# Value bias folded into the output bias, the last value tile evicted by ScalarE, chunks rounded two tiles earlier, and the experts' weights loaded in two parts

## The chip, the core and the metric

One core of one Trainium2 chip runs the whole program. The metric is the device time in microseconds (us). TensorE (PE) does the matrix products, VectorE (DVE), ScalarE (ACT) and GpSimd (POOL) the elementwise work, and SyncE (SP) issues most of the transfers.

## What is computed

A gated cross-attention layer, then a layer with eight experts of which each token uses one. x is 32 batches of 100 tokens by 256; the context is 32 batches of 1444 positions by 256; there are 16 heads of 16.

```python
q, k, v = proj(layernorm(x), Wq, bq), proj(ctx, Wk, bk), proj(ctx, Wv, bv)      # per head
scores = clip(q @ k.T / sqrt(16), -50, 50);  masked positions become -50
probs = softmax(scores);  probs = probs / (probs.sum(-1) + 1e-8)
delta = clip(rs, 0, 0.3) * ((probs @ v) @ Wo.T + bo)
x = x + tanh(g_xattn) * (layernorm(delta) * gamma + beta)
h = layernorm(x);  expert, weight = the largest router logit of a token, and its softmax share of the top two
x = x + tanh(g_ffn) * weight * (silu(h @ gate_e.T) * (h @ up_e.T)) @ down_e.T
```

## The kernel before, in words

**Opening.** x is normalised, transposed and multiplied by Wq in five blocks of 640 tokens. Products that need more than one pass's precision are made of three: each operand is split into a rounded part (hi) and what is left (lo), and TensorE adds hi·hi, hi·lo and lo·hi. The transfers of the parameters are issued by ScalarE's queue (lines 1097 to 1105, the last eight being Wo in pieces of 16 rows) and by SyncE's.

**Attention.** A batch's 1444 positions are four chunks of 361; a chunk is three tiles of 120, 120 and 121 positions. `g` counts chunks through all batches (128), `u` the 12 tiles of a batch, `v = u % 3` the tile's place in its chunk. For each tile TensorE makes the scores of all 16 heads (`scores`, L1324, 24 products), ScalarE takes the exponential of four PSUM banks at once (`expo`, L1156), VectorE clips it in place (`clip`, L784), and TensorE multiplies it with the values (`weigh_values`, L1345). The scores of the next tile may begin only when the exponential has read the banks. The values of a chunk's tiles are all used in its third tile's turn, one chunk's tile late: at `v == 2` TensorE works off tiles `u-3`, `u-2`, `u-1`.

Beside this, the keys and values of the next chunk are made. The chunk comes by a transfer into one single buffer, `at_raw` (`load_chunk`, L422), which waits until the chunk before it is split. ScalarE rounds it to `at_p` (`split_hi`, L1144), VectorE subtracts (`split_lo`, L736). At `v == 0` TensorE projects the keys in two halves, into PSUM banks 0 and 1; VectorE takes the first half out (`keys_first`, L742 and L744), ScalarE and VectorE the second (`keys_hi`, L1138; `keys_second`, L750). At `v == 1` TensorE writes the values of tiles 0 and 1 to bank 0, when `keys_first` is through with it, and those of tile 2 to bank 1. VectorE adds the value bias while it takes them out: `value_pair` (L765) and `value_last` (L777).

**Side work.** A batch's finished context is gathered, transposed, divided by its denominators, multiplied by Wo (`project_ctx`, L1371), and the bias is added (`keep_delta`, L828) in the next batch's turn; its layer norms, residual and routing follow one batch later. GpSimd takes the roots of the two variances (L577, L583), splits the queries of the batch after next (`stage_q`, L521 to L527), and writes the token's record to memory (`scatter`, L597). VectorE copies the split queries to their place when a batch's last scores are done (`place_q`, L757).

**Order.** Nothing is scheduled by a planner. Each engine has its program written out; batches 0, 1 and 31 are unrolled, 2 to 30 are a loop. An engine works strictly in the order written, and every wait is on a counter. In `attend`, the text of each engine names what is done in tile u.

**Experts' weights.** Before batch 1's chunks SyncE issues 33 transfers (L454), once GpSimd has cleared a buffer (`clear_weights`, L556): eight pieces of the gate and up matrices (352 KB each), and 25 of the down matrix. GpSimd waits for all 33 and splits them into hi and lo (L562, L564), half before `stage_q(2)` and half after it.

The last part, from about 1320 us on, sorts the tokens by expert and runs the expert layer over 32 tiles of 128 tokens.

## Time and profile before

| | |
|---|---|
| median of 3 runs | 1445.54 us (1444.71 to 1447.08) |
| the profiled execution | 1443.04 us |
| its span in the trace | 1441.3 us |
| TensorE busy | 1352.4 us (94%) |
| TensorE weight loads busy | 1220.0 us (85%) |
| VectorE busy | 1210.9 us (84%) |
| ScalarE busy | 911.4 us (63%) |
| GpSimd busy | 439.9 us (31%) |
| moved by transfers | 105.6 MB, 73 GB/s on average |

The first 60 us are the opening, batches 0 and 1 last until 150 us, the loop until about 1285 us, batch 31 until about 1320 us, and the expert layer takes the rest. A trace line gives the start in us from the span's start, the duration, the engine, the line of the kernel, what is written and read, and in brackets how long the engine had been idle and who ended that.

### The profile page before, as it was taken

What the parts mean: (1) busy time and instruction counts of PE and PEld (TensorE: products, weight loads), DVE (VectorE), ACT (ScalarE), POOL (GpSimd) and SP (SyncE); (2) the same over time, 40 slices, a digit from 0 to 9 for tenths busy, and PEclk for the clock granted to TensorE, in tenths of its full rate; (3) what the DMA queues carried; (4) which work ended last, traced back from release to release, by engine and by line L of the source; (5) the groups of instructions that cost most, each with busy time, mean ns of one, the idle gap of its engine ahead of it and who ended that gap; (6) DMA issues with size and microseconds to landing.
All of it is one profiled execution on the core that took longest, in us unless ns stands there. A gap on an engine that the chain in (4) does not pass through costs nothing.

```text
span 1441.3 us, 65219 instructions
## 1 busy us (share of the span) xinstructions
PE 1352.4 (94%) x26484; PEld 1220.0 (85%) x26484; DVE 1210.9 (84%) x2527; ACT 911.4 (63%) x918; POOL 439.9 (31%) x552
## 2 busy tenths in 40 slices
PE   4979999999999999999999999999999999997587
PEld 3878888888888888888888888888888888886486
DVE  6558888888888898998888888898889889887455
ACT  1545666666666666666666666666666666664354
POOL 3349232222222222222222222222222222211255
PEclk9989999999999999999999999999999999998699
DMA  6152222222122222222222112222222222210231
GB/s 186 42 163 73 69 72 76 75 67 66 49 75 76 76 66 73 76 63 76 76 67 75 57 56 76 76 73 68 75 76 64 76 76 66 75 52 5 59 98 62
DMA packets 72241, 105.60 MB, mean 73 GB/s; under 512 B 6966, under 2 KB 52513, under 8 KB 72194
## 3 DMA queue, kind: packets, MB, share of 16 engines
q1 hardware_dynamic: 66914, 97.52, 22.5%
q0 software_dynamic: 3584, 6.62, 1.4%
q10 hardware_dynamic: 1696, 0.80, 0.2%
q8 instruction: 33, 0.54, 0.2%
q14 instruction: 14, 0.11, 0.0%
HBM read 64.23 MB, written 41.60 MB: 73 GB/s over the span
## 4 chain that ended last, share of the span: by engine, by line
PE 65%; DVE 14%; issue 10%; ACT 4%; SPq 2%; POOL 2%; DMA 1%; DVEq 1%; ACTq 0%; POOLq 0%
PE ps L1251 36%; PE ps L1324 16%; PE ps L1345 10%; ACT ex L1156 4%; DVE ex L784 3%; DVE at_p L736 3%; DVE v_last L777 2%; DVE qbd L757 1%; POOL out L639 1%; SPq L454 1%; DVE rec L862 1%; DVE st_d L832 1%; DVE dlt L828 1%; DMA mask_i<-mask_t 1%; PE ps L1360 1%
## 5 line engine op out<-in xcount | busy, mean ns | idle before, releaser
L1156 ACT ACTIVATE ex<-ps,m_bias,m_scale 120x1600 f32<-120x1600 f32 (+1 forms) x384 | 647.9, 1687 | 306.3 <-PE ps L1324 306.3
L784 DVE TENSOR_SCALAR ex<-ex 120x1600 f32<-120x1600 f32 (+1 forms) x384 | 419.8, 1093 | 13.2 <-ACT ex L1156 7.5
L1324 PE MATMUL ps<-qbd,kt_p 32*120 32x200 f32 (+1 forms) x9216 | 341.6, 278 | 19.6 <-ACT ex L1156 11.7
L1324 PEld LDWEIGHTS ps<-qbd,kt_p 32*120 32x120 f32 (+1 forms) x9216 | 274.6, 180 | 92.3 <-ACT ex L1156 38.6
L1251 PE MATMUL ps<-wv_p,at_p 128*120 128x256 f32 (+1 forms) x2304 | 322.0, 289 | 2.5 <-DVE kt_p L744 2.5
L1251 PE MATMUL ps<-at_p,wk_p 128*128 128x362 f32 x1536 | 307.2, 343 | 0.0
L1251 PEld LDWEIGHTS ps<-wv_p,at_p 128*120 128x120 f32 (+1 forms) x2304 | 284.4, 182 | 18.6 <-DVE kt_p L744 3.0
L1251 PEld LDWEIGHTS ps<-at_p,wk_p 128*128 128x128 f32 x1536 | 252.3, 191 | 13.3 <-issue 0.4
L597 POOL DMA_INDIRECT rec_d<-rec,slot_u x32 | 37.6, 1175 | 690.8 <-DVE slot_u L915 638.6
L1345 PE MATMUL ps<-ex,v_pair 120*17 120x100 f32 x8192 | 205.3, 249 | 2.5
L1345 PEld LDWEIGHTS ps<-ex,v_pair 120*17 120x17 f32 x8192 | 178.8, 98 | 9.8 <-DVE ex L784 9.3
L736 DVE TENSOR_TENSOR at_p<-at_raw,at_p 128x722 fp32r<-128x722 f32 x126 | 121.7, 966 | 4.6 <-ACT at_p L1144 4.6
L765 DVE TENSOR_TENSOR v_pair<-ps,bv_sb 120x512 f32<-120x512 f32 x128 | 88.5, 692 | 41.6 <-PE ps L1251 36.2
L742 DVE TENSOR_SCALAR kt_p<-ps,bk_sb 128x362 fp32r<-128x362 f32 x128 | 75.5, 590 | 48.4 <-PE ps L1251 48.4
L1345 PE MATMUL ps<-ex,v_last 121*17 121x100 f32 x4096 | 113.2, 251 | 2.1 <-DVE ex L784 2.1
L1138 ACT ACTIVATE kt_p<-ps,bk_sb 128x362 fp32r<-128x362 f32 x128 | 72.2, 564 | 66.6 <-PE ps L1251 66.6
L1144 ACT CAST at_p<-at_raw 128x722 fp32r<-128x722 f32 x126 | 98.4, 781 | 5.8 <-DMA at_raw<-ctx_t 5.8
L1345 PEld LDWEIGHTS ps<-ex,v_last 121*17 121x17 f32 x4096 | 83.2, 97 | 15.4 <-DVE ex L784 2.3
L744 DVE SCALAR_TENSOR_TENSOR kt_p<-ps,bk_sb,kt_p 128x362 fp32r<-128x362 f32 x128 | 76.2, 595 | 4.5
L750 DVE SCALAR_TENSOR_TENSOR kt_p<-ps,bk_sb,kt_p 128x362 fp32r<-128x362 f32 x128 | 75.6, 591 | 0.7 <-ACT kt_p L1138 0.7
L525 POOL TENSOR_TENSOR qraw<-qc,head_mask 128x200 f32<-128x200 f32 x64 | 65.5, 1024 | 0.0
L521 POOL TENSOR_TENSOR qst<-qc,head_mask 128x200 fp32r<-128x200 f32 x64 | 59.2, 925 | 11.8 <-DVE qbd L757 11.8
(162 smaller groups left out, 1249.3 us busy)
## 6 DMA issues: line engine op xcount, KB each, us to landing
at_raw<-ctx_t SPq DMA_DIRECT2D x128, 361.0 KB, 3.0
rec_d<-zeros SPq DMA_DIRECT2D x32, 1040.0 KB, 5.7
recs<-rec_d SPq DMA_DIRECT2D x32, 130.0 KB, 2.1
x_all<-x SPq DMA_DIRECT2D x5, 640.0 KB, 12.5
x_in<-x SPq DMA_DIRECT2D x32, 100.0 KB
w_gu<-w_ffn SPq DMA_DIRECT2D x8, 352.0 KB, 6.3
rec_d<-rec,slot_u POOLq DMA_INDIRECT x32, 2.9
out<-y_out,dest POOLq DMA_INDIRECT x32, 2.5
```

Of the source, the lines that this page charges most:

```text
L736: dve.tensor_tensor(at_p[:, s, 1, :, 0:CHUNK], at_raw[:], at_p[:, s, 0, :, 0:CHUNK].bitcast(F32), ALU.subtract).then_inc(at_lo, 1)
L742: dve.tensor_scalar(hi, kps(0), bk_sb[:, 0:1], None, ALU.add).then_inc(k_hi0, 1)
L744: dve.scalar_tensor_tensor(out=lo, in0=kps(0), scalar=bk_sb[:, 0:1], in1=hi.bitcast(F32), op0=ALU.add, op1=ALU.subtract).then_inc(k_ready, 1)
L750: dve.scalar_tensor_tensor(out=lo, in0=kps(1), scalar=bk_sb[:, 1:2], in1=hi.bitcast(F32), op0=ALU.add, op1=ALU.subtract).then_inc(k_ready, 1)
L765: dve.tensor_tensor(v_pair[0:n, c % 2, :, :, 0:HD], ps[0:n, 0, 0:2 * D].rearrange("p (t h d) -> p t h d", t=2, h=H), bv_sb[0:n].rearrange( ...
L784: dve.tensor_scalar(e, e, EXP_LO, EXP_HI, ALU.max, ALU.min).then_inc(clipped, 1)
L1138: ac.activation(kt_p[:, 0, c % 2, 1], kps(1), ACT.Identity, bias=bk_sb[:, 1:2]).then_inc(k_hi1, 1)
L1144: ac.copy(at_p[:, s, 0, :, 0:CHUNK], at_raw[:]).then_inc(at_hi, 1)
L1156: ac.activation(ex[0:n, u % NE], sps[0:n], ACT.Exp, bias=column(m_bias, n, t, g), scale=column(m_scale, n, t, g)).then_inc(exped, 1)
L1251: last = pe.matmul(dst, lhs(a, k), rhs(b, k), start=q == 0, stop=q == len(todo) - 1)
L1324: last = pe.matmul(sps[0:n, i, m * HR * S:(m + 1) * HR * S], kt_p[rows, x_, c % 2, m, o:o + n], qbd[rows, y, m].rearrange("p h s -> p (h s ...
L1345: last = pe.matmul(ctx_ps(half)[32 * j:32 * j + VW, s * S:(s + 1) * S], vals, ex[0:n, u % NE, i, col:col + S], start=u % HALF == 0 and s = ...
```

## The change

Five things are done.

1. The value bias is no longer added to the values. Since the probabilities of a row sum to S/(S(1+1e-8)), a bias on all values adds Wo · bv/(1+1e-8) to the output. This vector is made once, in batch 0: VectorE spreads bv (`spread_value_bias`), TensorE multiplies by Wo (`project_bias`, four products at tile 10) and VectorE adds it to bo (`keep_bias`). `value_pair` becomes a plain copy.
2. `value_last` moves from VectorE to ScalarE, at the same tile (`v == 1`). `keep_delta` moves from the end of tile 10 on VectorE behind a wait for it.
3. `split_hi` moves on ScalarE from the tile `v == 1` to `v == 2`, and takes the chunk after the one it took (g + 3 in place of g + 2); `split_lo` moves on VectorE from `v == 2` to the next chunk's `v == 0`. A chunk is so split two tiles earlier than before.
4. Of the 33 weight transfers the eight of gate and up are issued before chunk 3 of batch 0 is loaded, and the 25 of the down matrix behind the four chunk loads of batch 1, in sevens and sixes. GpSimd waits for the two kinds apart.
5. Wo's eight transfers go from ScalarE's queue to SyncE's, with 16 small ones for bv behind them in pairs; the transfer that spread bv over 128 partitions goes.

```diff
             load_chunk(0, 0)
             load_rows(0)
             load_rows(B - 1)
+            for j in range(G):
+                for x_ in range(HR):
+                    n, at = (G * x_ + j) * HD, j * RT + x_ * HD
+                    sp.dma_start(wo_sb[at:at + HD], wo[n:n + HD]).then_inc(wo_loaded, 16)
+                    for m in range(KC):
+                        sp.dma_start(bv_col[at:at + HD, m:m + 1], bv.rearrange("(n o) -> n o", o=1)[m * P + n:m * P + n + HD]
+                                     ).then_inc(bv_loaded, 16)
             zero_rows(0)
-            for c in range(1, CPB):
+            for c in range(1, CPB - 1):
                 sp.wait_ge(at_lo, c)
                 load_chunk(0, c)
...
-            for k in range(SPLITS):
-                for lo, hi, at, n, src in sources(k):
-                    sp.dma_start(piece(k)[1][lo:hi, at:at + n].bitcast(F32), src).then_inc(w_loaded, 16)
+            for k in range(NGU):
+                load_part(k, sources(k)[0])
+            sp.wait_ge(at_lo, CPB - 1)
+            load_chunk(0, CPB - 1)
+            later = [(k, part) for k in range(NGU, SPLITS) for part in sources(k)]
 
             def batch_loads(b):
                 zero_rows(b)
                 for c in range(CPB):
                     sp.wait_ge(at_lo, b * CPB + c)
                     load_chunk(b, c)
+                    if isinstance(b, int) and b == 1:
+                        for k, part in later[c::CPB]:
+                            load_part(k, part)
...
             def split_weights(some):
-                pool.wait_ge(w_loaded, 16 * NWLOAD)
+                if NGU in some:
+                    pool.wait_ge(down_loaded, 16 * NDOWN)
+                else:
+                    pool.wait_ge(up_loaded, 16 * NGU)
...
-                dve.tensor_tensor(v_pair[0:n, c % 2, :, :, 0:HD],
-                                  ps[0:n, 0, 0:2 * D].rearrange("p (t h d) -> p t h d", t=2, h=H),
-                                  bv_sb[0:n].rearrange("p (h d) -> p h d", h=H).unsqueeze(1
-                                                                                       ).to_broadcast([n, 2, H, HD]),
-                                  ALU.add).then_inc(v_ready, 2)
+                dve.tensor_copy(v_pair[0:n, c % 2, :, :, 0:HD],
+                                ps[0:n, 0, 0:2 * D].rearrange("p (t h d) -> p t h d", t=2, h=H)
+                                ).then_inc(v_pair_ready, 1)
+            def spread_value_bias():
+                dve.wait_ge(bv_loaded, 16 * KC * G * HR)
+                dve.tensor_scalar(cn[:], bv_col[:].unsqueeze(2).to_broadcast([P, KC, P]), 1.0 / (1.0 + EPS_PROBS), None,
+                                  ALU.mult).then_inc(bv_spread, 1)
+            def keep_bias():
+                dve.wait_ge(bias_projected, 1)
+                dve.wait_ge(v_last_ready, CPB + 1)
+                dve.tensor_tensor(bo_sb[:], ps[:, 1, SIDE:SIDE + D], bo_sb[:], ALU.add).then_inc(bias_kept, 1)
...
-                    if v == 2 and after_next:
+                    if v == 0 and after_next:
                         split_lo(g + 2, c)
...
-                    if v == 1 and more:
-                        value_last(g + 1, c + 1)
-                    if u == UPB - 2 and p is not None:
-                        keep_delta(p)
+                    if u == UPB - 2:
+                        if p is None:
+                            keep_bias()
+                        else:
+                            if more:
+                                dve.wait_ge(v_last_ready, g + 2)
+                            keep_delta(p)
...
+            def value_last(g, c):
+                t = NKT - 1
+                ac.wait_ge(v_projected, g * NKT + NKT)
+                if not (isinstance(g, int) and g < NV):
+                    ac.wait_ge(pv_done, (g - NV) * UPC + NKT)
+                n = KEYS[t]
+                ac.copy(v_last[0:n, c % NV, :, 0:HD], vps(t)[0:n].rearrange("p (h d) -> p h d", h=H)
+                        ).then_inc(v_last_ready, 1)
...
-                    if v == 1 and not (last_batch and c >= CPB - 2):
-                        split_hi(g + 2, c)
+                    if v == 1 and not (last_batch and c == CPB - 1):
+                        value_last(g + 1, c + 1)
+                    if v == 2 and not (last_batch and c >= CPB - 3):
+                        split_hi(g + 3, c + 1)
...
             keys_hi(0, 0)
+            value_last(0, 0)
+            split_hi(2, 0)
...
+                        if u == 10 and p is None:
+                            project_bias(ps[:, 1, SIDE:SIDE + D])
```

How the rows move. **ScalarE, in the loop**, tiles 1 to 3 of a batch (`ex` is the exponential, `at_p` the rounding of a chunk, `kt_p` keys, `xn` the normalised residual). Before:

```order
L1156 ACTIVATE ex<-ps,m_bias,m_scale 120x1600
L1142 ISA
L1144 CAST at_p<-at_raw 128x2x361
L1152 REGISTER_ALU
L1154 REGISTER_ALU
L1156 ISA
L1156 ACTIVATE ex<-ps,m_bias,m_scale 121x1600
L1166 REGISTER_ALU
L365 REGISTER_ALU
L1169 ACTIVATE xn<-rec 100x256
```

Now:

```order
L1187 ACTIVATE ex<-ps,m_bias,m_scale 120x1600
L1164 REGISTER_ALU
L1166 ISA
L1168 COPY v_last<-ps 121x16x16
L1183 REGISTER_ALU
L1185 REGISTER_ALU
L1187 ISA
L1187 ACTIVATE ex<-ps,m_bias,m_scale 121x1600
L1173 ISA
L1174 ISA
L1175 CAST at_p<-at_raw 128x2x361
```

The rounding has gone behind the third exponential of the chunk, and the eviction of the last value tile stands in its old place.

**VectorE, in the loop**, from the copy-out of the value pair in tile 1 to the keys of tile 3. Before:

```order
L765 TENSOR_TENSOR v_pair<-ps,bv_sb 120x32x16
L781 REGISTER_ALU
L784 TENSOR_SCALAR ex<-ex 120x1600
L773 REGISTER_ALU
L775 ISA
L777 TENSOR_TENSOR v_last<-ps,bv_sb 121x16x16
L736 TENSOR_TENSOR at_p<-at_raw,at_p 128x2x361
L862 SCALAR_TENSOR_TENSOR rec<-mv_x,root_x 100x1
L864 COPY rec<-root_x 100x1
L781 REGISTER_ALU
L784 TENSOR_SCALAR ex<-ex 121x1600
L788 ISA
```

Now:

```order
L790 COPY v_pair<-ps 120x32x16
L805 REGISTER_ALU
L808 TENSOR_SCALAR ex<-ex 120x1600
L886 SCALAR_TENSOR_TENSOR rec<-mv_x,root_x 100x1
L888 COPY rec<-root_x 100x1
L805 REGISTER_ALU
L808 TENSOR_SCALAR ex<-ex 121x1600
L761 TENSOR_TENSOR at_p<-at_raw,at_p 128x2x361
L812 ISA
L814 TENSOR_TENSOR cb<-ps,cb 128x4x100
L766 ISA
L767 TENSOR_SCALAR kt_p<-ps,bk_sb 128x362
```

`v_last` is gone, and the subtraction `at_p` stands behind the clip of the chunk's last tile, ahead of the next keys.

**SyncE**, from the second chunk of batch 0 on. Before, all the weights follow chunk 3, and batch 1's first chunk comes after them (22 more rows of L454 stand where the rows break off):

```order
L422 DMA at_raw<-ctx_t 128x722 x3
L454 DMA w_gu<-w_ffn 128x704 x8
L454 DMA w_da<-w_ffn 128x256
L454 DMA w_da<-w_ffn 80x256
L454 DMA w_da<-w_ffn 48x256
```

Now:

```order
L428 DMA at_raw<-ctx_t 128x722 x2
L467 DMA w_gu<-w_ffn 128x704 x8
L428 DMA at_raw<-ctx_t 128x722
L442 DMA rec_d<-zeros 128x8x260
L428 DMA at_raw<-ctx_t 128x722
L467 DMA w_da<-w_ffn 128x256
L467 DMA w_da<-w_ffn 96x256
L467 DMA w_da<-w_ffn 64x256
L467 DMA w_da<-w_ffn 32x256
L467 DMA w_db<-w_ffn 48x256 x3
```

Chunk 3 now stands behind the eight large pieces.

## Rows read from the trace of the kernel before

**Rows 1.** Stretches: us, busy us of PE, PEld, DVE, ACT, POOL, clock, DMA share, GB/s
```profile
60.00:150.00 90.00, 79.07 (x1540) 71.29 (x1544) 63.83 (x89) 51.08 (x42) 54.71 (x42) 0.92 0.35 103
...
160.00:1280.00 1120.00, 1107.44 (x23046) 995.51 (x23043) 1001.54 (x2039) 759.25 (x688) 300.31 (x367) 1.00 0.23 71
```

**Rows 2.** Timeline of TensorE: scores of a loop batch's tiles 0, 2, 3, 4
```profile
424.31 0.71 PEld L1324 LDWEIGHTS ps<-qbd,kt_p 32*120 32x120 f32 x24 [0.37 <-DVE qbd L757]
...
430.44 0.89 PE L1324 MATMUL ps<-qbd,kt_p 32*121 32x200 f32 x24
...
433.73 0.88 PE L1324 MATMUL ps<-qbd,kt_p 32*120 32x200 f32 x24
...
437.02 0.88 PE L1324 MATMUL ps<-qbd,kt_p 32*120 32x200 f32 x24 [0.20 <-ACT ex L1156]
```

**Rows 3.** The same stretch: GpSimd's root, VectorE's clip, GpSimd's split, ScalarE's xn
```profile
430.19 0.55 POOL L583 TENSOR_TENSOR root_x<-wide_x,minus_half 100x1 f32<-100x1 f32 x1
...
430.63 2.23 DVE L784 TENSOR_SCALAR ex<-ex 120x1600 f32<-120x1600 f32 x1
...
431.41 0.61 POOL L525 TENSOR_TENSOR qraw<-qc,head_mask 128x200 f32<-128x200 f32 x1
...
434.79 0.61 ACT L1169 ACTIVATE xn<-rec 100x256 f32<-100x256 f32 x1 [1.49 <-DVE rec L864]
```

**Rows 4.** Timeline of batch 30, tiles 2, 3 and 4, TensorE and VectorE
```profile
1291.15 0.89 PE L1324 MATMUL ps<-qbd,kt_p 32*121 32x200 f32 x24
...
1291.21 0.98 DVE L784 TENSOR_SCALAR ex<-ex 120x1600 f32<-120x1600 f32 x1
...
1294.15 0.71 PEld L1324 LDWEIGHTS ps<-qbd,kt_p 32*120 32x120 f32 x24 [0.16 <-issue]
...
1297.15 0.88 PE L1324 MATMUL ps<-qbd,kt_p 32*120 32x200 f32 x24
```

**Rows 5.** The stretch of rows 2: VectorE's residual and keys, TensorE's values
```profile
426.19 0.48 DVE L849 SCALAR_TENSOR_TENSOR rec<-zed,root_d,x_in 100x256 f32<-100x256 f32 x1 [0.62 <-DVE zed L839]
...
427.21 0.59 DVE L744 SCALAR_TENSOR_TENSOR kt_p<-ps,bk_sb,kt_p 128x362 fp32r<-128x362 f32 x1
...
428.14 2.37 PE L1251 MATMUL ps<-wv_p,at_p 128*120 128x256 f32 x18
```

**Rows 6.** The page, part 5: subtraction of a chunk, value_pair (mean ns behind the bar)
```profile
L736 DVE TENSOR_TENSOR at_p<-at_raw,at_p 128x722 fp32r<-128x722 f32 x126 | 121.7, 966 | 4.6 <-ACT at_p L1144 4.6
...
L765 DVE TENSOR_TENSOR v_pair<-ps,bv_sb 120x512 f32<-120x512 f32 x128 | 88.5, 692 | 41.6 <-PE ps L1251 36.2
```

**Rows 7.** Timeline of the opening: ScalarE and its queue, TensorE
```profile
6.15 8.35 ACTq L1105 DMA_DIRECT2D wo_sb<-wo  x8
...
10.14 2.36 PE L1263 MATMUL ps<-ident,hs 128*128 128x128 f32 x10 [10.14 <-DVE hs L677]
...
22.99 0.29 ACT L1125 ACTIVATE tg<-scal 128x1 f32<-128x1 f32 x2 [5.89 <-DMA mask_i<-mask_t]
```

**Rows 8.** Timeline around the weights: GpSimd, ScalarE, SyncE's queue, ScalarE
```profile
58.91 3.53 POOL L556 MEMSET w_db<- 128x4096 f32 x1
...
67.01 1.69 ACT L1156 ACTIVATE ex<-ps,m_bias,m_scale 121x1600 f32<-121x1600 f32 x1 [0.75 <-PE ps L1324]
...
68.76 5.57 SPq L454 DMA_DIRECT2D w_gu<-w_ffn  x8
...
94.57 0.79 ACT L1144 CAST at_p<-at_raw 128x722 fp32r<-128x722 f32 x1 [5.78 <-DMA at_raw<-ctx_t]
```

**Rows 9.** The page, part 6: landing of one weight piece
```profile
w_gu<-w_ffn SPq DMA_DIRECT2D x8, 352.0 KB, 6.3
```

**Rows 10.** Timeline of TensorE's stalls in batch 0
```profile
81.08 0.52 PE L1324 MATMUL ps<-qbd,kt_p 32*120 32x200 f32 x2 [2.33 <-issue]
...
97.00 1.04 PE L1324 MATMUL ps<-qbd,kt_p 32*120 32x200 f32 x24 [4.52 <-ACT ex L1156]
```

**Rows 11.** Timeline of TensorE: a batch's product with Wo
```profile
419.45 1.02 PE L1371 MATMUL ps<-wo_sb,nt 128*100 128x256 f32 x4
```

57 lines of the change are left out of this document (31 added, 26 removed).

## The prediction

> **What bounds the kernel now.** The busy times by stretch come first. In the loop, 160 to 1280 us, TensorE is busy for 1107.4 of 1120 us at full clock, VectorE for 1001.5, ScalarE for 759 [rows 1]. So TensorE is the bound there, and a lighter VectorE gives nothing by itself; only what TensorE waits for can be won. Batches 0 and 1, 60 to 150 us, are another matter: TensorE is busy for 79.1 of 90 us at a granted clock of 0.92, so 10.9 us are idle and 0.08 x 90 = 7.2 us go to the lower clock, 18.1 us in all.
>
> Next comes the timeline of TensorE in the loop, by the starts of the scores. Undisturbed, tiles 2 and 3 last 3.00 us each, as batch 30 shows: 1291.15 to 1294.15 to 1297.15 [rows 4]. In a loop batch tile 2 lasts 3.29 (430.44 to 433.73) and tile 3 3.29 (to 437.02), and ahead of tile 0's scores the weight load stands idle for 0.37 [rows 2] where 0.16 is usual [rows 4]. That makes 0.21 + 0.29 + 0.29 = 0.79 us a batch. Each has a cause of its own. Tile 0's scores wait for the queries (`qbd`), whose copy stands behind the delta's moments on VectorE. In tile 2 the product with tile 1's exponentials waits for their clip, which took 2.23 us instead of the 0.98 of batch 30 [rows 3, 4]. It was issued at 430.63, while GpSimd's root (430.19 to 430.74) was running, and by its end at 432.86 it ran from 431.88, about when GpSimd's query split at 431.41 ended. In batch 30, where no query split follows, it ran at once, and neither stall is there. Tile 3's exponential starts late, because `norm_x1` before it (434.79, 1.49 us idle behind VectorE [rows 3]) came late; VectorE had been held by that same clip.
>
> **The change, part by part.** The terms are us of the profiled execution.
>
> *Start of the program.* ScalarE's queue is busy issuing Wo from 6.15 to 14.50; TensorE's first transposes end at 12.50, so ScalarE can begin up to some 3 us sooner [rows 7]. But at 22.99 it still waits for the last parameters, after 5.89 us of idleness. What is won before that is kept only so far as the parameters come earlier. Wo (256 KB) now comes behind them and bv's 128 KB spread are gone, which bears on their landing without showing by how much. Bounds 0 and 3; I take the middle, **-1.5**. The 24 transfers that SyncE issues more lie where it otherwise waits for chunk 0 to be split. At Wo's rate of 8.35/8 = 1.04 us each [rows 7] they take 25 us at most; were that wait shorter, chunk 1 would come late by the difference. I put it at nothing, as most of them are of 16 numbers only.
>
> *Weights.* Before, the 33 transfers stood between chunks 3 and 4, and ScalarE waited 5.78 us for chunk 4 [rows 8]; TensorE stood for 2.33 us amid the weights and for 4.52 us for that chunk [rows 10]. Now eight pieces stand ahead of chunk 3. They can start when the clearing ends, at 58.91 + 3.53 = 62.4. Before, issued over 68.76 to 74.33, the last of them landed some 6.3 us after it was issued [rows 8, 9], at about 80, or 11.2 us after the first issue. So now they end near 73.6, and a chunk behind them (as large as one piece, 11.2/8 = 1.4) near 75, less the 1.5 won before. ScalarE wants this chunk right behind the exponential of tile 2, and in order: no later exponential passes it. That exponential ended at 67.01 + 1.69 = 68.7 [rows 8]; by the first rounding, which now stands ahead of tile 0's exponential, it ends 0.4 later, at 69.1. The wait is 75.0 - 69.1 = 5.9 us. It takes the place of 2.33 + 4.52 = 6.85. The clock fell twice around those two and should fall once now: 7.2/3 = 2.4 less (a third fall came later in batch 1). Rounding ahead of tile 0: +0.4. Sum 5.9 - 6.85 - 2.4 + 0.4 = **-2.9**. Splitting these weights moves some 17 us ahead on GpSimd, into other tiles; I leave its price on VectorE as it was (the rest of the idle time, 10.9 - 6.85 = 4.1 us); the bounds are none of it and twice as much.
>
> *Bias.* The product with Wo is one more of those that took 1.02 us [rows 11]: **+0.9**, as its start overlaps its neighbour. Spreading and keeping the bias are two VectorE instructions of under 0.5 us where VectorE has nothing late in batch 0.
>
> *Value eviction.* `value_pair` costs 0.69 us as a sum from PSUM [rows 6]. As a copy it lies between that and, by the rate of the clip within SBUF (1600 elements in 0.98 [rows 4], so 512 in 0.31), 0.31. I take 0.65, near the row that reads PSUM. By the Trainium skill, "VectorE: DVE Perf Modes", section on mode 2x_2P, a source in PSUM cannot use the two-port mode; by that the upper end holds, by the clip's rate the copy would be some 0.35 shorter, which is what the first rival could use. `value_last` on ScalarE is 256 elements; 722 take 0.79 there [rows 8], so it is under that, by length 0.3 to 0.5. It runs when tile 2's values are projected, beside the scores that take 0.88 [rows 2] and that the next exponential waits for. So it costs **0** on the path; without that cover it would be 0.3 to 0.5 a chunk.
>
> *Rounding two tiles earlier.* On ScalarE it falls behind the exponential of `v == 2`, and 3.00 - 1.69 = 1.31 us lie between two of these: 0.79 fits, and in tile 2 0.79 + 0.61 for `norm_x1` [rows 3] is at most 0.1 too much; I take 0. On VectorE the subtraction, 0.97 on average [rows 6], now stands ahead of the keys. `keys_first` ended at 427.80 and the values started at 428.14 [rows 5], so tile 0 has a slack of 0.34. The residual ahead of it waited 0.62 for the centred delta and the root [rows 5], which now come early; against the subtraction's 0.9 (it overlaps its neighbour) that leaves +0.26: it fits, with 0.1 to spare.
>
> *The loop's three stalls.* Tile 11: the queries' copy has neither the subtraction nor the last value tile before it, and comes earlier by more than the 0.21: -0.21. Tile 3: ScalarE's `norm_x1` needs VectorE's affine, now right behind the clip: -0.29. Tile 2: the clip stays; moments and root come 0.26 later with the keys, GpSimd's run of instructions too, and the clip gets through that much later: +0.26. Tile 3 again: if GpSimd's second query split gets in ahead of clip or subtraction, the keys are up to 0.6 late; bounds 0 and 0.6, and I take 0.1. Sum -0.14 a batch, over the 29 batches of the loop and batch 31: **-4**.
>
> Total: -1.5 - 2.9 + 0.9 - 4 = -7.5. The profiled execution took 1443.04, so 1435.5; the median of runs is 1445.54, 2.5 above it, and gives **1438**.
>
> **Rivals.** A difference of 0.2%, 2.9 us, is about what a measurement of this kernel can tell from none.
>
> *The clip gets through first.* If it is issued ahead of GpSimd's root, or gets its turn right behind it, all 0.79 us goes: -0.79 + 0.1 = -0.69 a batch, -20.7, with -3.5 before the loop: 1421. For it: in batch 30 it did so from nearly the same place, 0.08 before the root's end against 0.11 [rows 3, 4]. Against it: both hang on the same moments, so their order stays as it is, and the clip now comes some 0.3 before the root's end. The Trainium skill, "SBUF — State Buffer", section on who interferes with whom, says that whichever starts first holds the shared port pair for the whole instruction and the other blocks; by that alone the clip would have run at the root's end, and it did not until two more instructions were through.
>
> *The subtraction makes the keys late.* This is the slower side. In tiles 0 and 3 it stands between the clip and `keys_first` while GpSimd is splitting queries or taking roots. If it is held up as the clip was, the values of tile 4 start 0.6 late and those of tile 0 0.1, and with +0.26 in tile 2 a batch is +0.96 - 0.5 = +0.46: 30 x 0.46 = +14, with -3.5 makes +10.5, so 1456. It decides from where new waits exceed 0.5 a batch. Against it: before, the subtraction took 0.97 on average [rows 6] over all its places, so it was seldom held up. By the same section of the skill an instruction with two SBUF inputs is one that GpSimd can hold up; it names the subtraction's kind, and raises this chance.
>
> *The weights' wait is only moved.* If the eight pieces with chunk 3 land later than reckoned, or GpSimd's splitting meets fuller tiles, the opening gives nothing back, and with the loop at -4 + 0.9 + up to 3: 1445, no change.
>
> **How the numbers follow.** The forecast 0.50 (its own range 1431 to 1443), the clip first 0.20, the late keys 0.17, the moved wait 0.13. The range reaches from 1418, the first rival with the opening's 3 us more, to 1450; it leaves out most of the late keys. Faster by over 0.2%: nearly all of the forecast and the first rival, 0.65. Within 0.2%: the moved wait and a rest, 0.17. Slower: 0.18.
>
> **What would show it.** Right: ScalarE idle some 6 us for chunk 3 near 68 us, and no wait for chunk 4; ScalarE's tanh before 22.99; tiles 11 and 3 at 3.00 us and tile 2 at 3.3 to 3.6 in the loop; `v_last` on ScalarE inside the scores' time. Wrong: tile 2 at 3.00 (first rival); TensorE waiting for `kt_p` in every batch (second); a wait for the rounding or for `v_last` in the loop, which no term has; an idle time over 9 us before 80 us.

## The result, and the profile after

The changed kernel takes **1420.85 us** (median of 4 runs, 1418.78 to 1421.93) against 1445.12 (1443.51 to 1447.08): ratio **0.983, 95% interval 0.9812 to 0.9847**. The profiled execution took 1420.11 us, its span is 1418.4. The prediction had 1438, so the change is faster, by 24.3 us instead of 7.5; the time is the one that the first rival gave, 1421.

The page, parts 1 and 4:

```profile
PE 1346.0 (95%) x26488; PEld 1220.9 (86%) x26488; DVE 1165.7 (82%) x2401; ACT 957.6 (68%) x1046; POOL 436.1 (31%) x552
...
PE 89%; DVE 4%; DMA 2%; SPq 1%; issue 1%; ACT 1%; POOL 1%; POOLq 0%; ACTq 0%; DVEq 0%
```

TensorE was busy for nearly the whole loop before, and still is. Its work is the same; the loop is shorter by the gaps. The busy time by stretch, with the columns of [rows 1]:

```profile
60.00:150.00 90.00, 80.24 (x1594) 72.12 (x1598) 69.60 (x88) 55.99 (x52) 54.58 (x45) 0.96 0.39 121
160.00:1280.00 1120.00, 1119.24 (x23497) 1012.51 (x23490) 967.52 (x1949) 812.81 (x815) 300.31 (x371) 1.00 0.23 70
```

In 1120 us of loop the idle time fell from 12.6 to 0.8 us; this view shows only part of what the loop gained. Where the 24 us went is read from the starts of the scores, batch by batch. Before, the first scores start at 59.88 us, batch 2 at 150.49, batch 31 at 1284.98; after, at 55.87, 143.40 and 1260.20. So the opening gave 4.0 us, batches 0 and 1 gave 3.1 (with the bias product in them), and the 29 batches between gave 17.7, which is 0.61 a batch (39.12 to 38.51). The rest of the program, from batch 31's first scores to the end, took 1.9 us longer (158.2 against 156.3, at a granted clock of 0.83 against 0.86), so the span is 22.9 shorter.

One loop batch of the changed kernel, scores of tiles 2 to 4 as TensorE's weight loads, and between them the instructions of [rows 3] (start us, us, engine, line, operation, out<-in, idle before and who ended it):

```profile
418.82 0.69 DVE L790 COPY v_pair<-ps 120x512 f32<-120x512 f32 x1
...
419.13 1.32 POOL L608 TENSOR_TENSOR root_x<-wide_x,minus_half 100x1 f32<-100x1 f32 x1
...
419.17 0.71 PEld L1358 LDWEIGHTS ps<-qbd,kt_p 32*121 32x121 f32 x24
...
419.43 0.98 DVE L808 TENSOR_SCALAR ex<-ex 120x1600 f32<-120x1600 f32 x1
419.63 0.83 POOL L612 COPY rec<-tok_f 100x1 f32 x1
...
422.17 0.71 PEld L1358 LDWEIGHTS ps<-qbd,kt_p 32*120 32x120 f32 x24 [0.16 <-ACT ex L1187]
...
425.19 0.71 PEld L1358 LDWEIGHTS ps<-qbd,kt_p 32*120 32x120 f32 x24 [0.23 <-ACT ex L1187]
```

Tiles 2 and 3 now last 3.00 us (3.29 each in [rows 2]). The clip took 0.98 us, not 2.23, and it is GpSimd that waits: its root of one column took 1.32 us instead of 0.55, and ended 0.04 after the clip. Yet the root was still issued first, 0.30 us ahead of the clip. By the medians over the loop tile 2 is 0.29 shorter, tile 3 0.29 and tile 11 0.13 (3.22 to 3.09), while tile 4 is 0.07 longer (TensorE's values waited for the keys in 24 batches) and tile 0 0.02; these make the 0.61.

The edits that the prediction priced, from the page (mean ns behind the bar):

```profile
L761 DVE TENSOR_TENSOR at_p<-at_raw,at_p 128x722 fp32r<-128x722 f32 x126 | 129.0, 1024 | 5.4 <-ACT at_p L1175 5.4
...
L1168 ACT COPY v_last<-ps 121x256 f32<-121x256 f32 x128 | 47.8, 374 | 107.3 <-PE ps L1285 107.3
...
L790 DVE COPY v_pair<-ps 120x512 f32<-120x512 f32 x128 | 87.3, 682 | 15.2 <-PE ps L1285 13.6
```

The opening and batch 0, where rows 7, 8 and 10 stood before:

```profile
19.53 0.30 ACT L1147 ACTIVATE tg<-scal 128x1 f32<-128x1 f32 x2 [5.78 <-DMA mask_i<-mask_t]
...
58.53 3.80 SPq L467 DMA_DIRECT2D w_gu<-w_ffn  x8
...
62.38 0.43 SPq L428 DMA_DIRECT2D at_raw<-ctx_t  x1
...
71.40 0.79 ACT L1175 CAST at_p<-at_raw 128x722 fp32r<-128x722 f32 x1 [5.59 <-DMA at_raw<-ctx_t]
...
73.83 1.53 PE L1358 MATMUL ps<-qbd,kt_p 32*120 32x200 f32 x24 [4.91 <-ACT ex L1187]
...
98.25 1.13 PE L1412 MATMUL ps<-wo_sb,cn 128*128 128x256 f32 x4
```

ScalarE waits 5.59 us for chunk 3, TensorE 4.91 behind it; both old stalls are gone. tanh runs 3.46 us earlier.

### The profile page after: what moved, and what is told of

Same layout as the page of the kernel before. It is cut to its first block, busy times and chain, and to the rows that moved or that the text cites. A ratio compares the mean times of both kernels' runs of the same rounds, so it can differ in the third digit from the quotient of the medians.

```text
span 1418.4 us, 64984 instructions
## 1 busy us (share of the span) xinstructions
PE 1346.0 (95%) x26488; PEld 1220.9 (86%) x26488; DVE 1165.7 (82%) x2401; ACT 957.6 (68%) x1046; POOL 436.1 (31%) x552
## 3 DMA queue, kind: packets, MB, share of 16 engines
q1 hardware_dynamic: 67682, 97.79, 22.9%
## 4 chain that ended last, share of the span: by engine, by line
PE 89%; DVE 4%; DMA 2%; SPq 1%; issue 1%; ACT 1%; POOL 1%; POOLq 0%; ACTq 0%; DVEq 0%
PE ps L1285 44%; PE ps L1358 21%; PE ps L1379 19%; PE ps L1405 2%; DVE ex L808 1%; ACT ex L1187 1%; PE ps L1394 1%; DMA at_raw<-ctx_t 1%; PE ps L1500 1%; DMA mask_i<-mask_t 1%; PE ps L1517 1%; DVE hs L702 0%; PE ps L1388 0%; DVE hst_p L708 0%; PE ps L1400 0%
## 5 line engine op out<-in xcount | busy, mean ns | idle before, releaser
L808 DVE TENSOR_SCALAR ex<-ex 120x1600 f32<-120x1600 f32 (+1 forms) x384 | 389.3, 1014 | 108.0 <-ACT ex L1187 108.0
L622 POOL DMA_INDIRECT rec_d<-rec,slot_u x32 | 46.5, 1453 | 673.8 <-DVE slot_u L939 622.4
L1379 PE MATMUL ps<-ex,v_pair 120*17 120x100 f32 x8192 | 199.7, 249 | 0.0
L761 DVE TENSOR_TENSOR at_p<-at_raw,at_p 128x722 fp32r<-128x722 f32 x126 | 129.0, 1024 | 5.4 <-ACT at_p L1175 5.4
L1168 ACT COPY v_last<-ps 121x256 f32<-121x256 f32 x128 | 47.8, 374 | 107.3 <-PE ps L1285 107.3
L790 DVE COPY v_pair<-ps 120x512 f32<-120x512 f32 x128 | 87.3, 682 | 15.2 <-PE ps L1285 13.6
```

Of the source, the lines that this page charges most:

```text
L761: dve.tensor_tensor(at_p[:, s, 1, :, 0:CHUNK], at_raw[:], at_p[:, s, 0, :, 0:CHUNK].bitcast(F32), ALU.subtract).then_inc(at_lo, 1)
L790: dve.tensor_copy(v_pair[0:n, c % 2, :, :, 0:HD], ps[0:n, 0, 0:2 * D].rearrange("p (t h d) -> p t h d", t=2, h=H)).then_inc(v_pair_ready, 1)
L808: dve.tensor_scalar(e, e, EXP_LO, EXP_HI, ALU.max, ALU.min).then_inc(clipped, 1)
L1379: last = pe.matmul(ctx_ps(half)[32 * j:32 * j + VW, s * S:(s + 1) * S], vals, ex[0:n, u % NE, i, col:col + S], start=u % HALF == 0 and s = ...
```

## The experiments

Four questions: what let the clip through, why it came at that moment, what the other parts gave, and where the opening and the first batches got their time. In each group the same chip ran all kernels beside the kernel before (its median 1444.16, 1444.52, 1445.15, 1445.84 and 1445.24 us in the five groups: runs 1 to 4, 5 to 8, 9 to 12, 13 to 15, and 16). "Offset" is the start of tile 1's clip less the start of the root, the median over the loop; "batch" is the median length of a loop batch, from one batch's first scores to the next's. In brackets behind a run's time stand its ratio to the kernel before and the interval of that.

**1. Is it the copy?** The changed kernel, `value_pair` with two inputs again (zeros in place of the bias):

```diff
-                dve.tensor_copy(v_pair[0:n, c % 2, :, :, 0:HD], ps[...])
+                dve.tensor_tensor(v_pair[0:n, c % 2, :, :, 0:HD], ps[...], zeros[...], ALU.add)
```

> The changed kernel, but value_pair is again a two-input instruction (PSUM plus a tile of zeros, 0.69 us like the copy), so the clip keeps its place in time. Moment theory (the clip wins because GpSimd's root is issued only 0.30 us ahead of it, before 0.44): nothing changes, a loop batch stays at 38.51 us, tile 2 at 3.00, the time at 1421. Copy theory (a plain copy from PSUM keeps GpSimd off the shared ports and hands them to the clip): the clip is held up again, tile 2 3.3 to 3.5 us, a batch 38.8 to 39.0, the time 1430 to 1436.

Measured: 1420.55 us (0.9838, 0.9821 to 0.9854), batch 38.51, offset 0.30, clip 0.98. Nothing changed: the kind of instruction is not what let the clip through.

**2. The copy alone, in the kernel before.**

```diff
-                dve.tensor_tensor(v_pair[...], ps[...], bv_sb[...], ALU.add).then_inc(v_ready, 2)
+                dve.tensor_copy(v_pair[...], ps[...]).then_inc(v_ready, 2)
```

> The kernel before with value_pair as a plain copy: it leaves the value bias out of the values of tiles 0 and 1. Moment theory: the clip is still issued 0.44 us behind the root and loses; a batch 39.1 us, time 1445. Copy theory: the clip gets through, tiles 2 and 3 at 3.00, a batch 38.5, time 1428.

Measured: 1444.46 (1.0004, 0.9993 to 1.0015), batch 39.12, offset 0.45, clip 2.22. Its copy takes 692 ns in the median, as the sum did. The plain copy by itself is worth nothing.

**3. Is it the moment?** The kernel before, with one more instruction of 100x1 on GpSimd ahead of `root_x`:

```diff
                 pool.wait_ge(x1_var, p + 1)
+                nc.gpsimd.tensor_tensor(idle[0:S], mv_x[0:S, 1:2], eps_ln[0:S], ALU.add)
```

> The kernel before with one more tiny GpSimd instruction ahead of the variance's widening, so that the root is issued some 0.2 us later and nothing else is changed. Moment theory: the clip, now issued within 0.3 us of the root, gets through; tiles 2 and 3 at 3.00, a batch 39.12 - 0.58 = 38.54, time 1445 - 17 = 1428, although work was added. Copy theory: value_pair still has two inputs, so the clip loses and, the root being later, by 0.2 more: a batch 39.1 to 39.3, time 1445 to 1451.

Measured: **1429.08** (0.9897, 0.988 to 0.9913), 15 us saved by adding an instruction; batch 38.59, offset 0.32, tiles 2 and 3 at 3.00 and 3.05. Timeline, VectorE and GpSimd:

```profile
463.77 0.20 POOL L582 TENSOR_TENSOR idle<-mv_x,eps_ln 100x1 f32<-100x1 f32 x1 [3.91 <-DVE mv_x L859]
463.89 0.69 DVE L767 TENSOR_TENSOR v_pair<-ps,bv_sb 120x512 f32<-120x512 f32 x1 [0.20 <-PE ps L1253]
...
464.19 1.33 POOL L585 TENSOR_TENSOR root_x<-wide_x,minus_half 100x1 f32<-100x1 f32 x1
...
464.50 0.98 DVE L786 TENSOR_SCALAR ex<-ex 120x1600 f32<-120x1600 f32 x1
```

The root comes 0.13 us later against the clip, and the loop looks like that of the changed kernel, but for batch 2: there the offset was 0.43, and the clip lost (2.27 us).

**4. The changed kernel with the rounding put back** (first part in the third tile, second in the second, no `split_hi` ahead of the loop):

```diff
-                    if v == 0 and after_next:
+                    if v == 2 and after_next:
                         split_lo(g + 2, c)
...
-                    if v == 2 and not (last_batch and c >= CPB - 3):
-                        split_hi(g + 3, c + 1)
+                    if v == 1 and not (last_batch and c >= CPB - 2):
+                        split_hi(g + 2, c)
```

> The changed kernel with split_hi and split_lo back at their old tiles (v == 1 and v == 2, chunk g + 2). Moment theory: VectorE's residual and moments come 0.26 us sooner, the root again some 0.44 ahead of the clip, and the clip loses: tile 2 at 3.29, a batch 38.8 to 39.0, time 1430 to 1436. Copy theory: value_pair is a copy, the clip gets through, a batch 38.4 to 38.5, time 1420 or less by the opening's 0.4.

Measured: 1416.41 (0.9804, 0.978 to 0.9829), its highest time of four, 1418.90, below the lowest of run 1, 1419.28, though the intervals overlap a little; the expectation missed. The offset was 0.38 to 0.40 in nearly all batches of the loop: the edge. Five batches lost the clip (2, at an offset of 0.49, and 3, 8, 10, 25), the others did not; the median batch took 38.51 us, the mean with the five 38.60. Timeline of batches 4, 5 and 10, GpSimd and VectorE:

```profile
221.60 0.55 POOL L608 TENSOR_TENSOR root_x<-wide_x,minus_half 100x1 f32<-100x1 f32 x1
221.99 1.00 DVE L808 TENSOR_SCALAR ex<-ex 120x1600 f32<-120x1600 f32 x1
222.10 0.93 POOL L612 COPY rec<-tok_f 100x1 f32 x1
...
260.12 1.40 POOL L608 TENSOR_TENSOR root_x<-wide_x,minus_half 100x1 f32<-100x1 f32 x1
...
260.50 0.98 DVE L808 TENSOR_SCALAR ex<-ex 120x1600 f32<-120x1600 f32 x1
...
453.23 0.55 POOL L608 TENSOR_TENSOR root_x<-wide_x,minus_half 100x1 f32<-100x1 f32 x1
453.62 2.29 DVE L808 TENSOR_SCALAR ex<-ex 120x1600 f32<-120x1600 f32 x1
453.74 0.18 POOL L612 COPY rec<-tok_f 100x1 f32 x1
```

At 0.38 (batch 5) the clip goes first and the root waits for it; at 0.39 (batches 4 and 10) either the token copy behind the root waits (0.93 instead of 0.18 us) or the clip does, and for good. The two batches are not alike, though: unrounded, the offset is 0.393 in batch 4 and 0.395 in batch 10. Batches 0 and 1 took 81.5 us instead of 87.5: with the late rounding chunk 3 is wanted later, and ScalarE waited 0.20 for it.

**5. The rounding move alone, in the kernel before.** The diff of run 4, the other way round.

> The kernel before with the rounding and the subtraction of a chunk two tiles earlier, and nothing else. What is settled so far: the clip of tile 1 gets through when it is issued less than 0.39 us behind GpSimd's root. The subtraction ahead of the keys should bring the root 0.15 later and leave the clip: 0.30, so tiles 2 and 3 at 3.00. My theory: a batch 38.5 to 38.7 (value_last is still on VectorE and holds tile 11's queries, 0.1 to 0.2), time 1445 - 15 = 1430 less or more 3. Rival, that the value tile's move to ScalarE made the room: the clip still loses, a batch over 39.0, time 1443 to 1447.

Measured: 1427.79 (0.989, 0.9865 to 0.9915); batch 38.57, offset 0.37, clip 0.98, tiles 2 and 3 at 3.00. So this one move makes the loop's gain. Ahead of the loop it costs: TensorE stood 9.73 us for chunk 4, which here lies behind all weights.

**6. `value_last` on ScalarE alone, in the kernel before.**

```diff
-                dve.tensor_tensor(v_last[...], vps(t)[...], bv_sb[...], ALU.add).then_inc(v_ready, 1)
+                ac.copy(v_last[...], vps(t)[...]).then_inc(v_ready, 1)
```

> The kernel before with value_last on ScalarE and nothing else; it leaves the value bias out of the last tile of each chunk. From the changed kernel with its rounding back (0.38 to 0.40, mostly won): my theory is that this move alone brings the clip to about 0.39 too, so that the clip wins in most batches and a batch is near 38.6, time about 1430; if it stays at 0.45, the clip loses, tiles 2 and 3 at 3.29, tile 11 at 3.0 to 3.2, and the time is 1440 to 1446.

Measured: 1443.63 (0.9999, 0.9984 to 1.0014), batch 39.11, offset 0.45. Nothing either way; the theory that this move alone brings the clip to the edge missed.

**7. The clip later, in the changed kernel:**

```diff
+                    if u == 1 and q is not None:
+                        dve.memset(idle[:, 0:144], 0.0)
                     clip(b * UPB + u, u)
```

> The changed kernel with one small memset (144 numbers, about 0.15 us) on VectorE ahead of the clip of tile 1, in batches 2 to 31. Moment theory: the clip is issued some 0.45 us behind the root in place of 0.30 and loses again; tiles 2 and 3 go to 3.3 to 3.5 and 3.0 to 3.3, the time from 1421 to 1430 to 1440. Rival (an ordinary cost of 0.15 us in a stretch with slack): tile 2 stays at 3.00 and the time at 1421.

Measured: 1424.02 (0.9865, 0.984 to 0.989), offset 0.46, and the clip was **not** held (0.93 us), where 0.45 had lost in runs 2 and 6. The clip's own start does not decide alone; the theory missed. A batch took 38.60 us, 0.09 of it more in tile 4 than in the changed kernel.

**8. Wo asked for by SyncE, in the kernel before.**

```diff
-                    ac.dma_start(wo_sb[...], wo[n:n + HD]).then_inc(wo_loaded, 16)
+                    sp.dma_start(wo_sb[...], wo[n:n + HD]).then_inc(wo_loaded, 16)
```

> The kernel before with Wo's eight transfers on SyncE's queue behind chunk 0, bv's spread transfer kept on ScalarE's. In the changed kernel the last parameters are there at 19.53 us in place of 22.99. Theory that Wo did it: tanh at 19.5 to 20.0, the first scores at 56 to 56.5, time 1445 - 3.5 = 1441.5. Rival, that bv's 128 KB did a good part: tanh at 21 to 22.5, first scores 57.5 to 59, time 1443 to 1445.

Measured: 1442.66 (0.9991, 0.9977 to 1.0004). tanh at 21.32, first scores at 57.56, the rival's figures; in this execution a longer wait for chunk 4 (8.45 us) ate what the opening gave.

**9. The weights in two parts alone, in the kernel before.**

```diff
-            for c in range(1, CPB):
+            for c in range(1, CPB - 1):
...
-            for k in range(SPLITS):
+            for k in range(NGU):
...
+            sp.wait_ge(at_lo, CPB - 1)
+            load_chunk(0, CPB - 1)
...
+                        for k, part in later[c::CPB]:
+                            load_part(k, part)
```

> The kernel before with one part of the change alone: the gate/up pieces are asked for in one group after the third context chunk, the last chunk of batch 0 behind them, and the down pieces in five groups behind the chunks of batch 1, with GpSimd waiting for each half by itself. Rounding, values, biases and Wo stay. Prediction's step (weights -2.9 us, of which batches 0 and 1 carry all): first scores at 59.9 as before, batch 2 at about 147 to 148, loop batch 39.12, about 1441.5 to 1443. Rival, after the run with the rounding put back, where batches 0 and 1 took 81.5 us against 90.6 before: the late rounding wants its chunks later, so nothing waits for the weights any more, batch 2 at 141 to 143, and 1435 to 1438.

Measured: **1434.91** (0.9926, 0.991 to 0.9943); batch 39.12, batches 0 and 1 in 84.0 us instead of 90.6. That is the rival's figure (1435 to 1438), and batch 2 starts at 143.37. Timeline, SyncE's queue and ScalarE:

```profile
67.77 0.33 SPq L423 DMA_DIRECT2D at_raw<-ctx_t  x1
...
74.23 0.80 ACT L1157 CAST at_p<-at_raw 128x722 fp32r<-128x722 f32 x1 [0.27 <-DMA at_raw<-ctx_t]
```

With the old rounding chunk 3 is wanted only at 74.2 us, and it is there: no chunk is waited for.

**10. The clip later by a copy from PSUM**, in the changed kernel, against run 7:

```diff
+                dve.tensor_copy(idle[0:n], ps[0:n, 0, 0:P + 16])
                 dve.tensor_copy(v_pair[0:n, c % 2, :, :, 0:HD], ps[...])
```

> The changed kernel with one instruction more on VectorE in each value_pair: a copy of 144 columns from PSUM into scratch ahead of the copy of v_pair. It puts tile 1's clip some 0.15 us later behind the root, at 0.45 to 0.48, as the memset in front of the clip did, but what stands directly in front of the clip is v_pair's copy from PSUM as in the kernel before. Theory 'what VectorE held as the root ended': the clip now loses as in the kernel before (2.2 us, tiles 2 and 3 at 3.2 to 3.3), batch 38.9 to 39.1, 1433 to 1440. Rival 'the changed program leaves the gap open at that offset whatever stands ahead': clip about 1.0 us, batch 38.5 to 38.65, 1421 to 1426.

Measured: 1434.20 (0.9916, 0.9896 to 0.9936), batch 38.95, offset 0.52:

```profile
462.10 0.55 POOL L609 TENSOR_TENSOR root_x<-wide_x,minus_half 100x1 f32<-100x1 f32 x1
462.60 0.18 POOL L613 COPY rec<-tok_f 100x1 f32 x1
462.61 2.17 DVE L810 TENSOR_SCALAR ex<-ex 120x1600 f32<-120x1600 f32 x1
```

The clip loses in the changed kernel too once it comes late enough: some 13 us for a delay of 0.22 us. It is tile 2 that grew, to 3.50; tile 3 stayed at 3.01.

**11. The rounding put back and the root late** (runs 4 and 3 together).

> The changed kernel with the rounding put back and, in front of root_x's widening on GpSimd, one more instruction of 100x1. The root comes some 0.13 us later, so the clip stands 0.25 to 0.28 behind it, off the edge at 0.38 to 0.40 where five batches lost. Moment theory: the clip gets through in all 30 batches, root 1.3 to 1.4 and clip 0.98 in each; five lost batches of 0.5 us come back and nothing else moves: 1413 to 1415. Rival 'the extra instruction costs what it takes' (0.13 us a batch on the way to xn and the logits): 1416 to 1420.

Measured: **1415.19** (0.9796, 0.9779 to 0.9812), offset 0.25, clip 0.98 in every batch, batches 0 and 1 in 80.8 us. It has the lowest time of all, 5.7 us under the changed kernel; against run 4 the intervals overlap.

**12. and 13. A memset in front of the clip, in the kernel before**, of 8 and of 144 columns (diff as in run 7).

> The kernel before with a memset of 8 columns on VectorE directly in front of tile 1's clip in every batch of the loop. Nothing else moves; the clip comes up to 0.07 us later (0.45 to 0.52 behind the root). Theory 'a write of VectorE in front keeps the way open': the clip is issued behind an instruction that touches SBUF alone and gets through at about 1.0 us though its offset is that at which it lost; GpSimd's token copy waits for it; tiles 2 and 3 at 3.00, batch 38.6, 1427 to 1431. Rival 'the offset alone decides': the clip waits as before or longer (2.2 us), 1444 to 1446.

> The kernel before with a memset of 144 columns on VectorE directly in front of tile 1's clip in each batch of the loop: the converse of the changed kernel with the same memset, where a clip recorded 0.46 us behind the root got through. The clip is issued at 0.55 to 0.62 behind the root. Theory 'VectorE at work in SBUF across the root's end, some 0.2 us long, keeps the token copy out': clip about 0.95 us, token copy of 0.9 us, tiles 2 and 3 at 3.00, batch 38.6, 1427 to 1432. Rival 'in this program GpSimd's token copy comes first whatever VectorE does': clip 2.1 to 2.2 us, batch 39.1, 1443 to 1446.

Measured: 1445.16 (1.0003, 0.999 to 1.0016), offset 0.47, clip 2.21; and 1444.99 (0.9993, 0.9982 to 1.0003), offset 0.61, clip 2.07. Both rivals were right: a memset as such keeps nothing open. In run 13 it started 0.51 us behind the root, together with the token copy, and neither held up the other (0.18 us each):

```profile
469.25 0.55 POOL L584 TENSOR_TENSOR root_x<-wide_x,minus_half 100x1 f32<-100x1 f32 x1
469.76 0.18 POOL L588 COPY rec<-tok_f 100x1 f32 x1
469.76 0.18 DVE L967 MEMSET idle<- 128x144 f32 x1
469.86 2.08 DVE L785 TENSOR_SCALAR ex<-ex 120x1600 f32<-120x1600 f32 x1
```

**14. Chunk 3 ahead of the gate/up pieces, in the changed kernel.**

```diff
+            sp.wait_ge(at_lo, CPB - 1)
+            load_chunk(0, CPB - 1)
             for k in range(NGU):
                 load_part(k, sources(k)[0])
-            sp.wait_ge(at_lo, CPB - 1)
-            load_chunk(0, CPB - 1)
```

> The changed kernel with the last chunk of batch 0 asked for ahead of the eight gate/up pieces. Theory 'the chunk behind the pieces costs the changed kernel its 4.9 us wait ahead of tile 3': chunk 3 is in SBUF before the rounding asks, ScalarE's wait of 5.6 us and TensorE's of 4.9 us go, the pieces start 1 to 1.5 us later and nothing waits for them, batch 2 at 138 to 139, loop batch 38.51: 1415 to 1417.5. Rival 'the wait moves to the next chunk or to GpSimd's weights': batch 2 at 142 to 144, 1419 to 1422.

Measured: 1417.92 (0.9806, 0.9788 to 0.9823), batches 0 and 1 in 85.5 us. Between the two: the wait for chunk 3 is gone, and a smaller one for chunk 4 takes part of its place:

```profile
78.23 0.79 ACT L1175 CAST at_p<-at_raw 128x722 fp32r<-128x722 f32 x1 [3.35 <-DMA at_raw<-ctx_t]
```

**15. Wo on SyncE, and no value bias at all, in the kernel before.**

> The kernel before with Wo asked for by SyncE and the value bias left out altogether: no spread transfer of it on ScalarE's queue, and both value copies without it, so the output lacks the value bias. With Wo moved alone the mask's last transfer let tanh start at 21.3 us, first scores at 57.6. Theory 'the bias' spread transfer holds up the masks behind it': tanh at 19.3 to 19.8, first scores at 55.6 to 56.1, as in the changed kernel, loop batch 39.12, 1440 to 1442. Rival 'it is the way SyncE's requests fall, not the bias': tanh at 21 or later, first scores at 57 or later, 1442 to 1444.

Measured: 1442.24 (0.998, 0.9968 to 0.9993); tanh at 20.20, first scores at 56.26, batch 39.12. It falls between the two expectations: scores nearly as early as in the changed kernel (55.87), tanh not. SyncE's issue of the masks, from the kernel before, this run and the changed kernel:

```profile
8.28 6.75 SPq L419 DMA_DIRECT2D mask_i<-mask_t  x3
```
```profile
7.00 6.14 SPq L419 DMA_DIRECT2D mask_i<-mask_t  x3
```
```profile
6.99 5.51 SPq L425 DMA_DIRECT2D mask_i<-mask_t  x3
```

The three mask transfers, for which tanh waits, are all asked for at 15.03, 13.14 and 12.50 us. In the eight kernels in which ScalarE's queue was issuing Wo beside them, the three took 5.9 to 7.5 us to issue, in the other ten 4.7 to 6.1. Their start is another matter: with Wo moved alone (run 8) they still began at 7.67 us, and only without the bias' spread transfer at 7.0.

**16. The memset of run 7, longer** (216 columns): same start, later clip.

> The changed kernel with a memset of 216 columns (144 before) directly in front of tile 1's clip. The memset still starts 0.36 us behind the root, inside the 0.38 up to which a clip got in; the clip comes at 0.52 to 0.56, where a clip behind a copy from PSUM lost at 0.52. Theory 'what counts is when VectorE's first instruction in SBUF is issued, and the clip follows on its heels': clip about 0.95 us, token copy stretched past 0.9, tiles 2 and 3 at 3.00, batch 38.6 to 38.7, 1423 to 1427. Rival 'the gap at 0.46 is narrow': the clip comes after the token copy and loses (2.1 us), batch 38.9 to 39.1, 1433 to 1438.

Measured: 1426.15 (0.9868, 0.9851 to 0.9884), batch 38.69, offset 0.54, clip 0.93 in every batch of the loop:

```profile
460.86 0.55 POOL L609 TENSOR_TENSOR root_x<-wide_x,minus_half 100x1 f32<-100x1 f32 x1
461.24 0.24 DVE L991 MEMSET idle<- 128x216 f32 x1
461.37 0.99 POOL L613 COPY rec<-tok_f 100x1 f32 x1
461.40 0.93 DVE L809 TENSOR_SCALAR ex<-ex 120x1600 f32<-120x1600 f32 x1
```

A clip at 0.54 gets in where one at 0.52 lost (run 10). What differs is when VectorE starts its first instruction on SBUF alone, behind `value_pair`: here it is the memset, at 0.38, and GpSimd's token copy, issued at 0.51, waits until the clip is through. By that first start the loops of all kernels fall in order (medians, but for run 4):

| VectorE's first SBUF instruction behind the root | clip held up | runs |
|---|---|---|
| 0.25 to 0.38 us | no | changed kernel, 1, 3, 5, 7, 11, 14, 16; 4 at 0.38 |
| up to 0.393 | no, but the root is mostly on time and the token copy waits | 4 |
| 0.394 and 0.395 | yes | 4, batches 3, 8, 10 and 25 |
| 0.45 to 0.52 | yes | kernel before, 2, 6, 8, 9, 10, 12, 13, 15 |

By the unrounded starts none of the 522 loop batches of the 18 kernels is out of order. Two things keep this from being the mechanism. First, `value_pair` ends 0.01 to 0.08 us behind that start in every run, and its end puts the batches in the same order, so the two can't be told apart. And the memset itself does not seem to hold anything, for in runs 7 and 16 it started at 0.37 and 0.38 and the root took its 0.55, where a clip at 0.37 (run 5) made it 1.39. Second, the edge is that of the loop. In batch 31, the unrolled last one, the clip got in at 0.47 in the kernel before, the token copy waiting for it, and so it did at 0.47 to 0.48 in runs 2, 6, 8, 9, 12 and 15 and at 0.62 in run 13:

```profile
1290.74 0.55 POOL L583 TENSOR_TENSOR root_x<-wide_x,minus_half 100x1 f32<-100x1 f32 x1
...
1291.24 0.99 POOL L587 COPY rec<-tok_f 100x1 f32<-100x1 f32 x1
```

(The clip between them is in [rows 4], at 1291.21; what those rows and the prediction call batch 30 is batch 31.) In batch 31 no query split stands behind the token copy, and its addresses are constants where the loop has registers. No run tells which of the two moves the edge, so what decides at the edge is open; that the moment decides in the loop is not.

## Why the prediction was wrong, step by step

**The step that failed is "Tile 2: the clip stays".** It put +0.26 us a batch there; the trace showed -0.29 in tile 2 (3.29 to 3.00), 0.55 us a batch or some 16 us over the loop, which is nearly the whole miss of 17. It rested on the sentence under the first rival, "both hang on the same moments, so their order stays as it is, and the clip now comes some 0.3 before the root's end". That place for the clip was right (0.30 behind the issue of a root of 0.55, so 0.25 before its end), and it was taken as evidence against. The order was right too: the root was still issued first. And moments and root did come later, by 0.21 us counted from tile 1's scores, where 0.26 was reckoned. What was wrong is that the engine issued first keeps the way whatever the distance. The distance changed because root and clip do not hang on the moments alone. The root follows the moments by 0.54 us in both kernels. The clip follows `value_pair` by 0.61, and `value_pair` waits for the moments on VectorE or for TensorE's values, whichever is later. The same stretch of the kernel before and of the changed one:

```profile
468.77 0.18 DVE L857 BATCH_NORM_AGGREGATE mv_x<-st_x 100x2 f32<-100x6 f32 x1
...
469.14 0.69 DVE L765 TENSOR_TENSOR v_pair<-ps,bv_sb 120x512 f32<-120x512 f32 x1 [0.19 <-PE ps L1251]
469.31 0.55 POOL L583 TENSOR_TENSOR root_x<-wide_x,minus_half 100x1 f32<-100x1 f32 x1
469.75 2.23 DVE L784 TENSOR_SCALAR ex<-ex 120x1600 f32<-120x1600 f32 x1
```
```profile
457.09 0.18 DVE L881 BATCH_NORM_AGGREGATE mv_x<-st_x 100x2 f32<-100x6 f32 x1
457.32 0.69 DVE L790 COPY v_pair<-ps 120x512 f32<-120x512 f32 x1
...
457.62 1.32 POOL L608 TENSOR_TENSOR root_x<-wide_x,minus_half 100x1 f32<-100x1 f32 x1
457.93 0.98 DVE L808 TENSOR_SCALAR ex<-ex 120x1600 f32<-120x1600 f32 x1
```

Before, `value_pair` starts 0.37 behind the moments, 0.19 of it a wait for TensorE; after, 0.23, with no wait, since the rounding ahead has made the moments later than the values. So the offset falls from 0.44 to 0.31, across the loop's edge at 0.39; the moments came 0.21 later, the clip only 0.06. Run 5 shows that the rounding move alone does this, run 3 that a shift of the root does, and runs 1, 2 and 6 that the value evictions don't.

In the changed kernel other parts bring the clip nearer as well: with the rounding put back (run 4) it stands at 0.39, and no single other part tried in the kernel before moved it from 0.45 (runs 2, 6, 8, 9). Which of them together do it was not settled.

Run 10 is the kernel that the prediction described, the changed one with the clip held. There tile 2 took 3.50 us, +0.21 where +0.26 was put, tile 3 3.01, and a batch 38.95, -0.17 where -0.14 was put. So the sum for the loop was sound but for the one step.

**The first rival** had tile 2 at 3.00 as its sign, and that came. Its 1421 was met partly by chance: it had -20.7 us for the loop with batch 31 and -3.5 before it, and the trace shows -17.7, -7.1 and +1.9 behind the loop. Nor did either of its conditions occur: the clip was not issued ahead of the root and did not get its turn behind it, but got in ahead of a root issued 0.30 us before it.

**The rule of the Trainium skill cited against the first rival** ("SBUF — State Buffer", on who interferes with whom: whichever starts first holds the ports for the whole instruction) does not fit a root issued first. Here the root started 0.30 us ahead and was the one held up. It does fit the end of the race: the clip, once in, was never broken into. (In the kernel before it waited through three instructions behind the root, the token copy and two of the query split, not two as the prediction has it.)

**Tile 3, -0.29: right**, though through a clip that was earlier, not only through the affine behind it. **Tile 11, -0.21: nearly**, -0.13 measured. **Keys late, +0.1: right**, +0.07 in tile 4. One sign of being wrong did come: VectorE waited for `v_last` ahead of `keep_delta` in all 29 batches, 12.1 us in all, which no term has; it cost nothing, as tile 10 took 3.98 us before and after. The second rival is refuted in the loop: there TensorE waited for `kt_p` 24 times, 4.1 us in all, and the subtraction was seldom held (mean 1024 ns against 966).

**Value eviction, 0 on the path: right.** `v_last` took 0.374 us on ScalarE (0.3 to 0.5 was given); `value_pair` 0.682 instead of 0.692 on average (0.65 was taken, near the row that reads PSUM; the clip's rate within SBUF, 0.31, was the wrong neighbour). Runs 2 and 6: no difference. **Bias, +0.9: right in kind**, 1.13 us for the product; that it started as late as 98.25 bore on nobody, for the bias was kept at 100.6 and first used at 140.9.

**Weights, -2.9: right for the wait, too small for the part.** With the bias product batches 0 and 1 gave 3.1 us, where -2.9 + 0.9 = -2.0 was put. The wait for chunk 3 was 5.59 us where 5.9 was reckoned; TensorE's idle time there fell by 0.9 us, and the granted clock rose from 0.92 to 0.96, an estimated 3.7 us (0.08 of 90.6 less 0.04 of 87.5) where 2.4 was put. But run 9 shows the split of the weights to be worth -6.6 us when that wait is not there, and run 11 against the changed kernel shows batches 0 and 1 at 80.8 us instead of 87.5: the early rounding is what wants chunk 3 early. The term joined the two edits and so hid that one costs 6 and the other gives 7. In the loop, where the early rounding was to help, run 11 does as well without it (batch 38.52), and run 4 but for its five lost clips.

**Start of the program, -1.5: mis-sized**, -4.0 between the two profiled executions. First scores vary: 58.2 to 59.9 us over eight kernels with the old opening, 55.4 to 56.3 over eight with the new, 3.2 us between the means, just past the bound of 3 that was given. The missed link is SyncE's queue: the masks were not only landing late, they were asked for late (run 15). The 24 transfers that SyncE issues more took 11.3 us (25 at most were reckoned), and chunk 1 was asked for at 38.74 us, before at 42.76. Run 8 against run 15 leaves 1.3 us of first scores to the bias' spread transfer, which is within the spread of such starts (1.7 us with the old opening); how the 3.2 us divide between Wo and bias is open.

## What to carry to other kernels

When two engines contend for a resource in a pipelined loop, work out what each of the two hangs on and how much slack is between them, and look for the edge: here 0.13 us of relative timing was worth 0.5 us a batch, and an instruction that does nothing saved 15 us. An edit that only shifts when an instruction is issued can so be worth more than all that it was made for; try the shift by itself (one tiny instruction on either side) before paying for the edit, for an edit made for such a reason may cost elsewhere what it doesn't have to, as the early rounding did. And price edits that share a wait apart from each other as well as together.
